# A decoder layer on eight cores: weight transfers issued by GpSimd instead of SyncE

### Which function is being tuned?

```
x = layernorm(x + attn(x, w_qkv, w_o))          # causal, 16 heads of 32, scores * 1/sqrt(32)
x = layernorm(x + xattn(x, ctx, Wq, bq, Wk, bk))
    # q, k = ctx @ Wq.T + bq, ctx @ Wk.T + bk ; a = softmax(q @ k.T) ; x @ a.T
x = layernorm(x + ffn(x, w_gate, w_up, w_down))
    # bitlinear(x, w) = act_quant(x) @ weight_quant(w).T
    # act_quant: per row to 8 bit ; weight_quant: ternary, scaled by mean(|w|) of the whole matrix
    # inter = silu(bitlinear(x, w_gate)) * bitlinear(x, w_up)
    # out   = bitlinear(fwht(inter), w_down)     # Walsh-Hadamard over 2048
x: (4, 512, 512) f32, ctx: (4, 512, 256), w_gate, w_up: (2048, 512), w_down: (512, 2048)
```

### What does the change do?

SP keeps x, w_qkv, the constants that come with them, the context, the staging stores, the reads of the stacks, and the output. GpSimd now issues gate, up, down, w_o, x_own and the Hadamard matrices on its own queue. All four gate quarters are issued when its low halves of w_qkv are done; three up quarters after its rows of ones, once w_qkv's splits are all done; the fourth up quarter after the masks were converted and the cross projections are complete; w_o, x_own and the Hadamard matrices once the last k and q projections are complete; the down quarters when the ternary gate, and then the ternary up weights are made.

```diff
@@ block.sync
-            load_weights(0, 0)
             store_stage(0)
-            load_weights(0, 1)
             load_stacks(0)
-            load_weights(0, 2)
             store_stage(1)
-            load_weights(0, 3)
             load_stacks(1)
-
-            wait_full(sp, ("xproj", 0))
-            wait_full(sp, ("xproj", 1))
             store_stage(2)
-            load_weights(1, 0)
             store_stage(3)
-            load_weights(1, 1)
-
             wait_full(sp, ("k", NG - 1))
             wait_full(sp, ("q", NG - 1))
             load_stacks(2)
             load_stacks(3)
-            sp.dma_start(wo_raw[:], io["w_o"]).then_inc(wo_loaded, 16)
-            load_weights(1, 2, 3)
-            sp.dma_start(x_own[:], io["x_own"]).then_inc(own_loaded, 16)
-            sp.dma_start(hadamards[:], io["consts"][:, H128:MASKS]).then_inc(hadamards_loaded, 16)
-            for k in range(2):
-
-                wait_ternary(sp, k, range(4))
-                for q in (2 * k, 2 * k + 1):
-                    sp.dma_start(raw[2][q], io["down"][:, q, :]).then_inc(ffn_loaded[2][q], 16)
@@ block.gpsimd
+            def load_weights(k, *which):
+                for q in which:
+                    pool.dma_start(raw[k][q], io[("gate", "up", "down")[k]][:, q, :]).then_inc(ffn_loaded[k][q], 16)
...
             pool.wait_ge(v_split_ready, KD - 1)
+            load_weights(0, 0, 1, 2, 3)
             pool.wait_ge(consts_loaded, 16)
             for n in range(2):
...
             pool.wait_ge(stack_ones, 2 * HG)
 
+            pool.wait_ge(v_first_ready, 1)
+            pool.wait_ge(split_ready, 2 * KD)
+            load_weights(1, 0, 1, 2)
+            pool.wait_ge(consts_ready, N_CONSTS)
+            wait_full(pool, ("xproj", 0))
+            wait_full(pool, ("xproj", 1))
+            load_weights(1, 3)
+            wait_full(pool, ("k", NG - 1))
+            wait_full(pool, ("q", NG - 1))
+            pool.dma_start(wo_raw[:], io["w_o"]).then_inc(wo_loaded, 16)
+            pool.dma_start(x_own[:], io["x_own"]).then_inc(own_loaded, 16)
+            pool.dma_start(hadamards[:], io["consts"][:, H128:MASKS]).then_inc(hadamards_loaded, 16)
+
             pool.wait_ge(wo_loaded, 16)
             pool.tensor_copy(wo[0][:], wo_raw[:]).then_inc(wo_hi_ready, 1)
             pool.wait_ge(wo_hi_ready, 1)
             pool.tensor_tensor(wo[1][:], wo_raw[:], wo[0][:], ALU.subtract).then_inc(wo_lo_ready, 1)
 
             pool.wait_ge(wo_lo_ready, 1)
+            for k in range(2):
+
+                wait_ternary(pool, k, range(4))
+                load_weights(2, 2 * k, 2 * k + 1)
             pool.wait_ge(power_ready, 2)
```

More of the change, by code:

```diff
@@ L433, in load_stacks @@
                     sp.dma_start(stacks[2][96:128].bitcast(F32), stacks[0][96:128].bitcast(F32)).then_inc(rows_copied, 16)
-            def load_weights(k, *which):
-                for q in which:
-                    sp.dma_start(raw[k][q], io[("gate", "up")[k]][:, q, :]).then_inc(ffn_loaded[k][q], 16)
-            load_weights(0, 0)
             store_stage(0)
-            load_weights(0, 1)
             load_stacks(0)
-            load_weights(0, 2)
             store_stage(1)
-            load_weights(0, 3)
             load_stacks(1)
-            wait_full(sp, ("xproj", 0))
-            wait_full(sp, ("xproj", 1))
             store_stage(2)
-            load_weights(1, 0)
             store_stage(3)
-            load_weights(1, 1)
             wait_full(sp, ("k", NG - 1))
```

### What does the profiler show before the change?

How to read it: one execution, slowest core, us unless ns; L and a number is a source line. 1 busy time by engine, 2 the same in 40 slices (tenths; PEclk the granted TensorE clock), 3 DMA queues, 4 the chain that set the end, 5 groups by cost and what they waited for, 6 DMA issues and landing times.

```text
span 189.7 us, 3444 instructions; the slowest of 8 cores (179.5 to 189.7 us)
## 1 busy us (share of the span) xinstructions
PE 149.1 (79%) x1350; PEld 123.8 (65%) x1350; DVE 124.3 (66%) x233; ACT 93.5 (49%) x157; POOL 23.5 (12%) x29
## 2 busy tenths in 40 slices
PE   7483969955998974299596979849898999969980
PEld 7363747834767844167275868638798999858760
DVE  0243648341664795079986779985877778898972
ACT  2325347752169737038178145454754436756220
POOL 4003189000000000002910000010010000000011
PEclk9979999995799999669979699996999999996999
DMA  5999865999999599999507400560000000000002
GB/s 108 161 207 348 293 266 197 249 228 366 315 259 279 185 290 222 200 255 417 217 0 263 183 0 0 180 266 3 0 3 2 3 0 0 3 0 0 3 4 106
DMA packets 9134, 28.85 MB, mean 152 GB/s; under 512 B 1280, under 2 KB 2560, under 8 KB 7424
## 3 DMA queue, kind: packets, MB, share of 16 engines
q1 hardware_dynamic: 9120, 28.64, 50.8%
HBM read 24.58 MB, written 3.67 MB: 149 GB/s over the span
## 4 chain that ended last, share of the span: by engine, by line
PE 37%; DVE 23%; DMA 20%; SPq 8%; ACT 5%; issue 4%; POOLq 0%; POOL 0%; DVEq 0%
DMA stack<-staged_halves 10%; DMA w_raw<-w_qkv 7%; PE bank L1012 6%; DVE rounded L747 5%; PE bank L1044 4%; PE bank L870 4%; PE bank L931 3%; DMA staged_halves<-stage 3%; PE bank L871 3%; PE bank L872 3%; PE bank L969 3%; PE bank L1019 2%; PE bank L1029 2%; SPq L398 2%; SPq L427 2%
## 5 line engine op out<-in xcount | busy, mean ns | idle before, releaser
L709 DVE TENSOR_REDUCE neg_max<-bank 128x1 f32<-128x512 f32 (+1 forms) x24 | 16.2, 689 | 15.7 <-PE bank L933 15.3
L931 PE MATMUL bank<-stack 96*128 96x256 f32 (+1 forms) x32 | 14.5, 495 | 13.4 <-DMA stack<-staged_halves 10.7
L931 PEld LDWEIGHTS bank<-stack 96*128 96x128 f32 x32 | 8.1, 253 | 15.1 <-issue 11.4
L586 ACT ACTIVATE probs_a<-bank 128x512 f32<-128x512 f32 x16 | 9.1, 599 | 13.6 <-PE bank L953 13.5
L951 PE MATMUL bank<-stack 128*128 128x256 f32 x64 | 14.4, 323 | 1.0 <-ACT probs_a L586 0.8
L870 PE MATMUL bank<-xT_lo,wqkv_hi 128*128 128x512 f32 (+1 forms) x32 | 12.4, 387 | 2.2 <-DVE wqkv_lo L650 2.2
L951 PEld LDWEIGHTS bank<-stack 128*128 128x128 f32 x64 | 10.8, 201 | 2.9 <-issue 1.3
L650 DVE TENSOR_TENSOR wqkv_lo<-w_raw,wqkv_hi 128x1024 fp32r<-128x1024 f32 (+1 forms) x5 | 5.7, 1139 | 10.4 <-ACT wqkv_hi L529 10.0
L870 PE MATMUL bank<-wqkv_lo,xT_hi 128*128 128x512 f32 x16 | 7.1, 441 | 6.1 <-POOL wqkv_lo L485 3.5
L872 PE MATMUL bank<-xT_hi,wqkv_hi 128*128 128x512 f32 (+1 forms) x32 | 11.3, 352 | 0.0
L871 PE MATMUL bank<-xT_hi,wqkv_lo 128*128 128x512 f32 (+1 forms) x32 | 11.2, 351 | 0.0
(11 more groups left out here) (169 smaller groups left out, 409.4 us busy)
## 6 DMA issues: line engine op xcount, KB each, us to landing
gate_raw<-gate SPq DMA_DIRECT2D x4, 1024.0 KB, 11.0
up_raw<-up SPq DMA_DIRECT2D x4, 1024.0 KB, 13.3
down_raw<-down SPq DMA_DIRECT2D x4, 1024.0 KB, 6.2
staged_halves<-stage SPq DMA_DIRECT2D x8, 384.0 KB, 4.2
w_raw<-w_qkv SPq DMA_DIRECT2D x4, 512.0 KB, 11.4
stack<-staged_halves SPq DMA_DIRECT2D x8, 256.0 KB, 8.2
stack<-staged_halves SPq DMA_DIRECT2D x4, 384.0 KB, 6.1
x_raw<-x_T SPq DMA_DIRECT2D x4, 256.0 KB, 10.0
```

The costliest lines, as they stand in the source:

```text
L586: act.activation(out, scores, ACT.Exp, scale=SCALE).then_inc(emptied[bank], 1)
L709: dve.tensor_reduce(out, value, AX_X, ALU.max, negate=True).then_inc(emptied[bank], 1)
L931: pe.matmul(out[:, i * n:(i + 1) * n], stack[g][0:96, h, s * P:(s + 1) * P], stack[g][0:96, h, Q:Q + n], start=i == 0, stop=False)
```

### How fast was the old version?

| what | value |
|---|---|
| time, median of 3 runs (lowest to highest) | 190.54 us (189.11 to 191.22) |
| profiled execution: time, and span of its slowest core | 191.49 us, 189.7 us |
| TensorE busy | 149.1 us (79%) |
| VectorE busy | 124.3 us (66%) |
| ScalarE busy | 93.5 us (49%) |
| GpSimd busy | 23.5 us (12%) |
| the one transfer queue: moved, share of 16 engines | 28.64 MB, 50.8% |
| TensorE waiting for stack reads (line 931) | 10.7 us in 2 waits, longest 6.2 us |

### What was predicted before the run?

Up to 80 us the q and k round trip through HBM was taken to hold back TensorE. A loss of 7 us at group 0 and a gain of 3 at group 2 net 4 us more: 194.5 us, range 186 to 203.

### Faster or slower?

Slower: a run takes 9.0% more time than it did.

The kernel became slower: 207.63 us median of 4 runs (205.83 to 208.49) against 190.88 us for the kernel before, measured beside it. The ratio is 1.0899, 95% interval 1.0777 to 1.1021. The profiled core's span is 206.7 us, against 189.7 us before. Each time is the median over all runs of a kernel, while each ratio compares only the runs of both kernels in the faster of the chip's two states.

A forecast was written before the change was run, and what follows sets the result against it.

The forecast's parts named there:

- The place of the loss: Store and reads of group 0's q and k, against gate and up quarters on GpSimd's queue: a loss of 7 us.
- the long rows of the weights get more than half: At group 0's round trip, 8 KB weight rows leave the short q and k rows less than half the bandwidth.
- issuing on GpSimd costs little: GpSimd's instructions that issue the weight transfers were to cost little, as that engine idles; no size given.
- the reads of group 2 gain: Group 2's reads lose the up quarter ahead, 4 to 5 us; with w_o and x_own beside them, gain 3 us.
- the size of the backlog at group 0: Moving 2 MB of q and k with 5 MB of weights takes 27 us from 27 us on; landing near 54 us.
- a loss of 7 us: Group 0's stack landing: near 54 us instead of 44.7, a loss of 9, taken as 7.
- case of an even split: Group 0 with 261 GB/s split evenly: store and reads need 5.9 and 9.0 us, a loss of about 2 us.
- The later gain of 3 us: Group 2's reads, freed of the up quarter ahead but with w_o and x_own beside them: 3 us gained.
- The rival that fell: Even sharing or slow GpSimd issue: group 0 on time, later stall 5 us shorter, 186 us; faster by over 1% 0.27.

### Why was the prediction wrong?

For each group of heads, q and k are stored to HBM and read back as a "stack", and the score matmuls on TensorE wait for this round trip. The direction of the prediction was right: weights on a second queue compete with the round trip. The size was not: 4 us more (194.5 us, range 186 to 203) were forecast, and the ratio of 1.0899 makes it about 17 us.

**The main cause, as measured.** GpSimd put all eight gate and up quarters (8.4 MB) on its own queue between 25.4 and 36.5 us, and w_o beside the store of group 3. The transfer engines then served them together with the small, urgent transfers of SP. The store of group 0 took 14.05 us instead of 3.20 and its reads, counted from the last issue, 17.31 instead of 8.86; the stack was there at 63.6 us instead of 44.7. With the weights still on GpSimd's queue but mostly kept off the critical round trips, TensorE's wait for stacks fell from 31.9 to 0.3 us and the kernel took 193.85 us, 1.026 of the kernel before, where the change stands at 1.090. These rows are of the slowest core of each kernel, core 6 before and core 0 after; in the mean of the eight cores the stack landed 17.7 us later.

**What was right.** The place of the loss; that the long rows of the weights get more than half (18% of the bytes went to the store between 30 and 44 us, 0.79 MB against 3.60 MB); that issuing on GpSimd costs little (0.53 us for each transfer, on an idle engine); and that the reads of group 2 gain when no up quarter stands before them. They took 6.07 us instead of 10.43, a gain of 4.4 us where 4 to 5 was estimated. That it fits so well is partly luck: the mean gain of the eight cores is 2.9 us.

**The step that failed: the size of the backlog at group 0.** The prediction let 5 MB of weights pass before the stack landed, reckoned a landing at 54 us, and then took a loss of 7 us without a reason for taking less than the 9 it had worked out. In fact all eight quarters passed. The round trip has two legs, and the second can't be issued before the first has landed. The four gate quarters held up the store until 44 us; by then the four up quarters (the fourth no later than the rest, as it was issued at 35.9 us) stood ready to hold up the reads. From 25.4 us to the landing at 63.6 us the two queues moved 11.1 MB at 291 GB/s, where the prediction had 7 MB: 3.4 MB more of weights and the 0.8 MB of group 1's store, which it left out. The term was 18.9 us, not 7. Even its case of an even split was reckoned short: 5.9 us for a store that took 3.20, and 9.0 for reads that took 8.86, are 2.8 us more and not about 2.

**A part that was not seen: a new transfer waits before its first row.** SP's queue moved its first row 5.1 us after the store was issued, and 4.0 us after the reads were (issued from 44.06 us, first rows at 48.0). In the kernel before it was 0.8 us for the store. The wait stayed about as long, 4.8 and 4.7 us (in the second, one single row came earlier), when the weights came in transfers and rows a quarter the size, so neither row length nor transfer size explains it. An upper estimate of its worth is the sum of the two waits less 0.8 us for each, some 7.5 us of the 19. It is an upper one because the weights that moved meanwhile (1.07 MB from 30 to 34 us) would otherwise have moved beside the q and k rows. What makes a transfer wait stays open, and no run takes the wait away.

**The later gain of 3 us was a loss of 2.** The prediction set w_o and x_own beside the reads of group 2, and had no term for the store of group 3. But GpSimd waits for the last k and q projections, which the store of group 3 also waits for, and issued w_o at 82.62 us, between the two halves of that store (82.53 and 83.44). The store went from 2.99 to 9.47 us, a loss of 6.5 against the gain of 4.4. With these three transfers back on SP behind the reads, the store took 2.63 us and the kernel 201.87 us, about 5 us less than the change by the ratios.

**What came back at the end: 4.4 us on the profiled cores, 2.9 in the mean.** Behind the landing of group 2's stack the profiled core needed 105.85 us instead of 110.25. Much of this is a difference between cores: on the same core before and after, it ranges from 0.4 us (core 0) to 6.2 (core 6). About 1.6 us of it are one VectorE operation. Before, GpSimd's cast of w_o started just ahead of it, in the timeline of the kernel before:

```profile
88.93 1.93 POOL L497 CAST wo_hi<-wo_raw 128x2048 fp32r<-128x2048 f32 x1 [55.74 <-DMA wo_raw<-w_o]
...
89.14 2.26 DVE L748 TENSOR_SCALAR gate_t<-rounded 128x2048 bf16<-128x2048 int16 x1
```

After, the cast ran at 91.3 us, in TensorE's wait, and the same VectorE operation took 0.70 us. Before, it took 2.26 to 2.34 us on five of the eight cores, and after the change on none. The Trainium skill (SBUF — State Buffer, Who interferes with whom) says that such a VectorE operation and GpSimd can want the same pair of ports, which one of them then holds for a whole instruction. The rows agree: 2.26 us is the cast's remaining 1.72 us and some 0.5 us. What makes up the rest stays open; the granted clock was 0.94 there instead of 0.92.

**The rival that fell.** The way to a faster kernel was that the queues would share the bytes evenly, or that GpSimd would issue slowly. The first was refuted by the equal row counts: 165 and 165 rows in 4 us were 1.22 MB of weights and 0.20 MB of q and k. The second was refuted by the 2.28 us in which it issued four quarters. That GpSimd's software queue does the harm by itself was refuted in the main: with gate and up on ScalarE's hardware queue at nearly the same moments, the store took 13.18 us, the reads 16.61 us, and the kernel 204.18 us (ratio 1.060). What stays open is the gap between 1.060 and 1.090, whose intervals don't meet. The eight-core means put it at the store of group 3 and not at group 0, where the stacks landed at 58.9 and 59.4 us.

In the run that kept the weights off the round trips, group 0's stack landed 3.7 us earlier than in the kernel before, in the mean of the eight cores, and group 3's last store was issued no earlier (61.2 against 61.1 us): the late weights, for which ScalarE waited 21.9 us on the profiled core, took the gain back. That they explain all of the 2.6% is argued from these rows and the waits; no run shows it.

### What carries over to other kernels?

A queue of one's own for bulk loads takes away the order that a shared queue gave: the small transfer no longer waits behind one large one, but beside all that have been issued. Before moving loads, add up everything that the new queue can have in flight when the urgent transfer is issued, do so for each leg of a round trip, and look at which event releases both. Issue the bulk in pieces that wait for the urgent transfers to land, and watch that it isn't then too late for its own reader: in the run that held them back most carefully ScalarE waited 21.9 us for such weights.

### What did the runs show of the hardware?

- Two queues that both have work move equally many rows, whatever their length: 165 and 165 in 4 us (8 KB against mostly short rows), 262 and 262 with the weights in 2 KB rows. The bytes follow the row lengths.
- A transfer issued while another queue kept the transfer engines full moved its first row 4 to 5 us later (5.1 and 4.0 us after the change). It was the same for a software and a hardware queue: with gate and up on ScalarE's queue, the store issued from 27.1 us moved its first rows in the slice from 31 to 32 us. With the engines nearly idle, in the kernel before, the first rows of the same store came 0.8 us after its issue.
- In 15 us without any matmul (45 to 60 us) TensorE's granted clock was 0.51, its lower level of 1.2 GHz. Yet from the landing of group 0's stack to the last store of group 3 it was 19.9 us (63.6 to 83.44) against 19.5 before (44.7 to 64.17), so this cost next to nothing here (19.5 against 19.3 us in the mean of the eight cores).
